# Attention stage of a fused attention and expert kernel: the products with V and with ones moved into one block at the end of their pair

## The chip, the cores and the metric

The kernel runs on one core of a Trainium2 chip. The metric is the device time of one execution in microseconds (us). The kernel before takes 3528.72 us, the median of three runs (3524.98 to 3530.72). TensorE is called PE, VectorE DVE, ScalarE ACT, GpSimd POOL, SyncE SP.

## What is computed

Sixteen sequences of 512 tokens with 256 features go through a layer norm, and two branches are added to the input: an attention block, and a feed-forward block with eight experts, to which tokens are assigned in a balanced way. The change touches the attention block only:

```python
h = layer_norm(x) * ln_scale + ln_bias
c_q, c_kv = h @ w_down_q.T, h @ w_down_kv.T          # 128 latents each
q, k, v = c_q @ w_up_q.T, c_kv @ w_up_k.T, c_kv @ w_up_v.T   # 16 heads of 64
q, k = rope(q), rope(k)
attn = softmax(q @ k.T / 8)
out = (attn @ v) @ w_out.T + residual
```

The assignment takes, expert by expert, the 1024 best remaining tokens by a score; the kernel finds the limit by a search over bits, whose steps are placed between the steps of the attention.

## The kernel before

**Stages.** A layer norm stage, the attention stage with the search of the assignment inside it, and the expert stage follow one another. The attention stage handles the sixteen sequences one behind the other, two to one turn of a loop. An even sequence is the first of its two, an odd one the second. In each sequence there are eight pairs of heads, numbered p = 0 to 7; a counter g numbers pairs over all sequences.

**The work of one pair.** The scores are kept transposed: keys on partitions, queries along the row, in four blocks of 128 keys (`kt`). For the softmax the row maxima are taken first, from a coarser product:

- `project` (L431 to L433, three matmuls each) makes the four rotated halves qA, qB, kA, kB of pair p+2 in the one bank `at_mixed`; DVE's `rotate` (L867) reads each out, times cosine or sine, and POOL adds the halves into `qr` (L986) and `kr` (L993).
- ACT's `rounded` and `rounded_k` round them to the reduced format of TensorE's fast mode (`at_qC`, `at_kA`, `at_kB`; three casts L658, L659, L662 for each of the two heads, and two casts L667). What the rounding leaves over, the remainder, is made on DVE by `k_rest` (L850, once for each head) and `q_rest` (L855), and on POOL by its own `q_rest` (L979).
- `maxima(j)`, j = 0 to 3 (L491, two matmuls), writes products of pair p+1 to the one buffer `at_maxima`. DVE's `reduce` (L859) takes the maxima from it, and `maxima(j+1)` waits until it has read. `maxima_rows` (L496) transposes the result into the same buffer, and DVE's `row_maxima` (L873) spreads it for use in the scores.
- `scores(kt)` (L508, L509, four matmuls) writes one of two buffers `at_ring`, and ACT takes the exponential from it (`exps`, L675) into `at_probs`, which holds two pairs.
- `times_v(kt)` (L519, four matmul passes of 64 columns' width) sums the products with V in `at_out`. `denominators` (L529, sixteen passes) multiplies with ones, again in `at_mixed`. DVE transposes the denominators (`den_rows`, L881), takes `reciprocals` (L885, L887) and multiplies (`normalise`, L894).

At the end of a sequence `out_pair` (L544) multiplies the eight results with the output weights, eight matmuls a pair, in the buffer `at_maxima`, and the next sequence begins with `values` (L431 to L433 into `at_ring`), which ACT copies out (L685), the scores 0 and 1 of its pair 0, and the first `maxima` of pair 1.

**Routing.** Ahead of the steps of a pair DVE does `route_first` (asks the count of tokens above some candidates), and behind them `route_second` (takes the answer). The sum over partitions is made by POOL (`sum_partitions`, L1000). There are thirteen such sums for each expert: in all eight pairs of an even sequence and in pairs 0 to 4 of an odd one. The last two sequences have none; there POOL stores the order of tokens.

**Order.** Each engine has its own instruction queue, written out by hand and carried out in order; the engines meet by semaphores. On POOL the order in a pair is the remainder of q, the sum over partitions, the sum for q, the sum for k. The one buffer `at_mixed` goes round in the order that `x_order` lists. In the kernel before, the products with V and with ones of pair p-1 stand among the steps of pair p: two `times_v` ahead of the scores, the denominators behind scores 0 and 1, the other two `times_v` behind the projections qA and kA. The last pair of a sequence has them between the output products of pairs 0 to 5 and those of pairs 6 and 7.

## Time and profile before

| | |
|---|---|
| median of three runs | 3528.72 us |
| profiled execution, its time | 3519.53 us |
| its span | 3517.5 us |
| mean granted TensorE clock, share of full speed | 0.968 |
| busy share of the span: PE, PE weight loads, DVE, ACT, POOL | 90%, 51%, 66%, 42%, 28% |
| DMA share from 200 to 2750 us | 0.03 |
| attention: first and last `maxima_rows` | 193.4 and 3001.2 us |

The profile lists instructions with their start and duration. A matmul's recorded duration runs over the next one's start, so the pace of PE is read from start to start, not from durations. An idle time in brackets is that of the engine just before the instruction, with what ended it. Rows with the granted clock show it as a share of 2.4 GHz.

### The profile page before, as it was taken

The page shows a single profiled execution, that of the slowest core. Times are in us where ns is not written, and L with a number is a line of the kernel's source. Part 1 is how long each engine was busy: PE and PEld are TensorE (multiplying, and loading weights), DVE is VectorE, ACT ScalarE, POOL GpSimd, SP SyncE. Part 2 cuts the span into 40 slices and gives each one's busy share as a digit, 9 for nine tenths or more (in the row PEclk, how much of TensorE's full clock was granted, in tenths as well). Part 3 has the DMA queues.
Part 4 walks back from the last instruction along what each step waited for, and adds up shares of the span by engine and source line. Part 5 has one row for each costly group of instructions (what it writes and reads, how often), then busy time and mean ns, then how long its engine had stood idle before and what let it go on. Part 6 is the DMA issues. An engine that isn't in the chain of part 4 may idle for free. (4 is left out here: it accounts for less than half of the span.)

```text
span 3517.5 us, 42077 instructions
## 1 busy us (share of the span) xinstructions
PE 3150.4 (90%) x13308; PEld 1782.4 (51%) x13308; DVE 2330.2 (66%) x3435; ACT 1471.8 (42%) x1959; POOL 977.2 (28%) x780
## 2 busy tenths in 40 slices
PE   4589998999999989999999899999999999698888
PEld 1244544454545444545454545454545454387777
DVE  4468585858575858585858576858585747366655
ACT  3444453535344535453535353535344444132222
POOL 2222221212131212221312131312221434354543
PEclk8689999999999999999999999999999999899999
DMA  6300000000000000000000000000000000323231
GB/s 221 131 1 7 13 7 13 7 13 7 13 7 13 7 13 7 13 7 13 7 13 7 13 7 13 7 13 7 13 7 12 7 13 1 93 81 104 79 105 37
DMA packets 77835, 100.94 MB, mean 29 GB/s; under 512 B 16688, under 2 KB 60592, under 8 KB 77360
## 3 DMA queue, kind: packets, MB, share of 16 engines
q1 hardware_dynamic: 67248, 72.97, 6.3%
q0 software_dynamic: 10368, 25.21, 2.2%
q8 instruction: 117, 1.92, 0.2%
q14 instruction: 102, 0.84, 0.1%
HBM read 64.57 MB, written 33.59 MB: 28 GB/s over the span
## 5 line engine op out<-in xcount | busy, mean ns | idle before, releaser
L675 ACT ACTIVATE at_probs<-at_ring 128x1024 f32<-128x1024 f32 x512 | 523.8, 1023 | 725.8 <-PE at_ring L509 722.7
L859 DVE TENSOR_REDUCE at_mx<-at_maxima 128x2 f32<-128x1024 f32 x512 | 621.0, 1213 | 47.0 <-PE at_maxima L491 34.2
L519 PE MATMUL at_out<-at_probs,at_V 128*64 128x512 f32 x2048 | 520.6, 610 | 11.3 <-DVE at_oT L894 11.3
L491 PE MATMUL at_maxima<-at_kA,at_qC 128*128 128x512 f32 x1024 | 379.6, 452 | 103.9 <-DVE at_kA L850 61.2
L529 PE MATMUL at_mixed<-at_probs,ones 128*64 128x512 f32 x2048 | 466.9, 598 | 0.0
L850 DVE TENSOR_TENSOR at_kA<-at_kr,at_kA 64x512 fp32r<-64x512 f32 x256 | 206.5, 806 | 335.4 <-ACT at_kA L662 325.2
L508 PE MATMUL at_ring<-at_qC,at_kA 128*128 128x512 f32 x1024 | 421.9, 412 | 1.4 <-ACT at_V L685 0.3
L986 POOL TENSOR_TENSOR at_qr<-at_rot 128x512 f32<-128x512 f32 x128 | 162.6, 1271 | 922.0 <-issue 604.4
L509 PE MATMUL at_ring<-at_qD,at_kB 72*128 72x512 f32 x1024 | 407.9, 398 | 0.0
L491 PEld LDWEIGHTS at_maxima<-at_kA,at_qC 128*128 128x128 f32 x1024 | 157.2, 191 | 453.6 <-DVE at_mx L859 226.5
L979 POOL TENSOR_TENSOR at_qD<-at_qr,at_qC 64x512 fp32r<-64x512 f32 x128 | 210.3, 1643 | 511.8 <-ACT at_kA L662 511.6
L881 DVE STREAM_TRANSPOSE at_den_t<-at_mixed 128x512 f32<-128x512 f32 x128 | 91.8, 717 | 386.1 <-PE at_mixed L529 384.0
L658 ACT CAST at_qC<-at_qr 64x512 fp32r<-64x512 f32 x256 | 158.0, 617 | 341.1 <-POOL at_qr L986 334.9
L529 PEld LDWEIGHTS at_mixed<-at_probs,ones 128*64 128x64 f32 x2048 | 137.1, 136 | 269.1 <-issue 269.1
L508 PEld LDWEIGHTS at_ring<-at_qC,at_kA 128*128 128x128 f32 x1024 | 194.8, 190 | 146.0 <-DVE at_qD L873 64.2
L544 PE MATMUL at_maxima<-at_wo,at_oT 128*128 128x256 f32 x1024 | 240.1, 394 | 30.2 <-DVE at_qD L873 30.2
L1240 PE MATMUL ff_ps_o<-ff_w,ff_hh 128*128 128x256 f32 x1536 | 210.5, 288 | 43.4 <-DVE ff_hh L1318 43.4
L685 ACT COPY at_V<-at_ring 128x1024 f32<-128x1024 f32 x64 | 64.9, 1015 | 430.6 <-PE at_ring L433 430.6
L544 PEld LDWEIGHTS at_maxima<-at_wo,at_oT 128*128 128x128 f32 x1024 | 196.6, 196 | 79.3 <-DVE at_qD L873 35.4
L1240 PEld LDWEIGHTS ff_ps_o<-ff_w,ff_hh 128*128 128x128 f32 x1536 | 201.9, 192 | 59.3 <-DVE ff_hh L1318 51.4
L519 PEld LDWEIGHTS at_out<-at_probs,at_V 128*64 128x64 f32 x2048 | 115.7, 135 | 222.1 <-issue 178.3
L509 PEld LDWEIGHTS at_ring<-at_qD,at_kB 72*128 72x128 f32 x1024 | 195.4, 191 | 39.4
(162 smaller groups left out, 4829.1 us busy)
## 6 DMA issues: line engine op xcount, KB each, us to landing
rows_scratch<-ln_zb SPq DMA_DIRECT2D x16, 1024.0 KB, 8.5
at_zr<-rows_scratch SPq DMA_DIRECT2D x32, 512.0 KB, 3.4
ff_raw<-in_w SPq DMA_DIRECT2D x16, 1024.0 KB, 8.2
ln_x<-in_x SPq DMA_DIRECT2D x16, 512.0 KB, 3.9
rows_scratch<-at_zr SPq DMA_DIRECT2D x16, 512.0 KB, 3.0
raw_wq<-in_wq SPq DMA_DIRECT2D x1, 1024.0 KB
raw_wk<-in_wk SPq DMA_DIRECT2D x1, 1024.0 KB
at_wo<-in_woT SPq DMA_DIRECT2D x1, 1024.0 KB
```

What stands on the lines that cost most here:

```text
L491: last = T.matmul(mb[:, i], qC[:, par, head, q * P:(q + 1) * P], kA[:, par, head], start=True, stop=True)
L508: T.matmul(slot[:, head], kA[:, par, head, keys], qC[:, par, head], start=True, stop=False)
L509: last = T.matmul(slot[:, head], kB[0:DH + MROWS, par, head, keys], qD[0:DH + MROWS, par, head], start=False, stop=True)
L519: last = T.matmul(po[head * DH:(head + 1) * DH], V[:, kt, h * DH:(h + 1) * DH], probs[:, p % 2, kt, head], start=(kt == 0), stop=(kt == TQ ...
L529: last = T.matmul(xb[head * DH:(head + 1) * DH], t["ones"][:, 0:DH], probs[:, p % 2, kt, head], start=(kt == 0), stop=(kt == TQ - 1))
L544: last = T.matmul(mb[:, q // 2, (q % 2) * D:(q % 2 + 1) * D], oT[:, p, q * P:(q + 1) * P], wo[:, p], start=(p == 0 and q % 2 == 0), stop=( ...
L675: A.activation(probs[:, p % 2, kt], ring[ring_local(b, "S", p, kt) % 2][:], ACT.Exp, scale=SCALE).then_inc(ring_read, 1)
L850: V_.tensor_tensor(kA[o, par, head], kr[s], kA[s, par, head].bitcast(F32), ALU.subtract).then_inc(alo_ready, 1)
L859: V_.tensor_reduce(mx[:, 2 * j:2 * j + 2], mb[:], AX.X, ALU.max, negate=True).then_inc(m_read, 1)
L979: G.tensor_tensor(qD[0:DH, p % 2, 0], qr[0:DH], qC[0:DH, p % 2, 0].bitcast(F32), ALU.subtract).then_inc(qlo_ready, 1)
L986: G.tensor_tensor(qr[:], rot[:, 0], rot[:, 1], ALU.add).then_inc(qr_ready, 1)
L1240: last = T.matmul(acc(q), xx, ww, start=(f == 0 and m == 0 and q % 2 == 0), stop=(f == NF - 1 and m == 2), skip_group_check=True)
```

## The change

On PE a pair now has its scores, maxima and projections first, without anything of the pair before: scores 0 and 1, maxima 0, qA, maxima 1, scores 2, qB, maxima 2, scores 3, kA, maxima 3, kB, `maxima_rows`. Behind them stands one block of the same pair: `times_v` 0 to 2, the denominators, `times_v` 3. Pair 0 gets such a block, and the last pair's block no longer stands between output products: all eight follow it. `x_order` puts the denominators of pair p last in pair p. On ACT all eight casts for pair p+1 stand ahead of the four exponentials of pair p, where casts and exponentials took turns. On DVE both `k_rest` and `q_rest` stand ahead of `den_rows` and the first reduction, and `normalise` comes behind the second reduction, where it was behind the fourth. POOL's and SP's queues are the same, and no operation is added or removed but an empty first part in pair 0.

```diff
@@ x_order
             for p in range(PAIRS):
-                order += [("den", p - 1)] if p else []
                 order += [(w, p + 2) for w in ("qA", "qB", "kA", "kB")] if p + 2 < PAIRS or kind != "odd_last" else []
                 order += [("list", j) for j in range(2) if LIST_AT.get((kind, j)) == p]
-            return order + [("den", PAIRS - 1)]
+                order += [("den", p)]
+            return order
@@ tensor queue
-                    if p:
-                        times_v(*prev, 0)
-                        times_v(*prev, 1)
                     scores(b, g, p, 0)
                     scores(b, g, p, 1)
-                    if p:
-                        denominators(b, xs, p - 1)
                     mxs(0)
                     proj("qA")
-                    if p:
-                        times_v(*prev, 2)
                     mxs(1)
+                    scores(b, g, p, 2)
                     proj("qB")
-                    scores(b, g, p, 2)
                     mxs(2)
+                    scores(b, g, p, 3)
                     proj("kA")
-                    if p:
-                        times_v(*prev, 3)
                     mxs(3)
-                    scores(b, g, p, 3)
                     proj("kB")
                     if nxt:
                         maxima_rows(g + 1)
...
                             earlier(xs, i, j)
+                    for kt in range(TQ - 1):
+                        times_v(b, g, p, kt)
+                    denominators(b, xs, p)
+                    times_v(b, g, p, TQ - 1)
 
                 g = PAIRS * b + PAIRS - 1
                 pe.wait_ge(m_rows, g + 1 if last else g + 2)
-                for p in range(PAIRS - 2):
-                    out_pair(b, p)
-                for kt in range(TQ - 1):
-                    times_v(b, g, PAIRS - 1, kt)
-                denominators(b, xs, PAIRS - 1)
-                times_v(b, g, PAIRS - 1, TQ - 1)
-                for p in (PAIRS - 2, PAIRS - 1):
+                for p in range(PAIRS):
                     out_pair(b, p)
@@ scalar queue
                         rounded(g + 1, p + 1, 0, done)
+                        rounded(g + 1, p + 1, 1, None)
+                        rounded_k(p + 1)
                     exps(b, g, p, 0)
-                    if nxt:
-                        rounded(g + 1, p + 1, 1, None)
                     exps(b, g, p, 1)
-                    if nxt:
-                        rounded_k(p + 1)
                     exps(b, g, p, 2)
@@ vector queue
                         k_rest(g + 1, p + 1, 0)
+                        k_rest(g + 1, p + 1, 1)
+                        q_rest(g + 1, p + 1)
                     if p:
                         den_rows(xs, g - 1, p - 1)
                     red(0)
-                    if nxt:
-                        k_rest(g + 1, p + 1, 1)
                     turn("qA")
                     if p:
                         reciprocals(xs, g - 1, p - 1)
                     red(1)
+                    if p:
+                        normalise(b, last, g - 1, p - 1)
                     turn("qB")
-                    if nxt:
-                        q_rest(g + 1, p + 1)
                     red(2)
                     turn("kA")
                     red(3)
-                    if p:
-                        normalise(b, last, g - 1, p - 1)
                     turn("kB")
```

TensorE's queue behind the scores 1 of a middle pair to its maxima 1, before (`at_ring` scores, `at_mixed<-at_probs,ones` denominators, `at_out` products with V, `at_maxima` maxima, `at_mixed<-at_cl` projections):

```order
L525 REGISTER_ALU
L529 MATMUL at_mixed<-at_probs,ones 64x512 x8
L482 REGISTER_ALU
L488 ISA
L491 MATMUL at_maxima<-at_kA,at_qC 128x512 x2
L469 REGISTER_ALU
L431 MATMUL at_mixed<-at_cl,at_wq 128x512
L432 MATMUL at_mixed<-at_cl,at_wq 128x512
L433 MATMUL at_mixed<-at_cl,at_wq 128x512
L519 MATMUL at_out<-at_probs,at_V 64x512 x2
L482 REGISTER_ALU
L491 MATMUL at_maxima<-at_kA,at_qC 128x512 x2
```

The same place in the changed kernel:

```order
L509 MATMUL at_ring<-at_qD,at_kB 128x512
L482 REGISTER_ALU
L488 ISA
L491 MATMUL at_maxima<-at_kA,at_qC 128x512 x2
L469 REGISTER_ALU
L431 MATMUL at_mixed<-at_cl,at_wq 128x512
L432 MATMUL at_mixed<-at_cl,at_wq 128x512
L433 MATMUL at_mixed<-at_cl,at_wq 128x512
L482 REGISTER_ALU
L491 MATMUL at_maxima<-at_kA,at_qC 128x512 x2
```

Between these two maxima now stands one projection alone.

The end of the pair on TensorE in the changed kernel, from `maxima_rows` to the next scores:

```order
L496 MATMUL at_maxima<-ident,at_mx 8x128
L519 MATMUL at_out<-at_probs,at_V 64x512 x4
L516 REGISTER_ALU
L519 MATMUL at_out<-at_probs,at_V 64x512 x2
L525 REGISTER_ALU
L526 REGISTER_ALU
L529 MATMUL at_mixed<-at_probs,ones 64x512 x8
L519 MATMUL at_out<-at_probs,at_V 64x512 x2
L503 REGISTER_ALU
L508 MATMUL at_ring<-at_qC,at_kA 128x512
```

Before, only the first of these rows with `at_out` stood between `maxima_rows` and the scores.

VectorE's queue from the first `k_rest` of a middle pair to the rotation of qA, before:

```order
L849 ISA
L850 TENSOR_TENSOR at_kA<-at_kr,at_kA 64x512
L878 REGISTER_ALU
L881 STREAM_TRANSPOSE at_den_t<-at_mixed 128x512
L858 ISA
L859 TENSOR_REDUCE at_mx<-at_maxima 128x2
L849 REGISTER_ALU
L850 TENSOR_TENSOR at_kA<-at_kr,at_kA 64x512
L863 REGISTER_ALU
L866 REGISTER_ALU
L867 TENSOR_TENSOR at_rot<-at_mixed,at_cos 128x512
```

and in the changed kernel (its lines lie 14 lower):

```order
L835 ISA
L836 TENSOR_TENSOR at_kA<-at_kr,at_kA 64x512
L835 REGISTER_ALU
L836 TENSOR_TENSOR at_kA<-at_kr,at_kA 64x512
L841 TENSOR_TENSOR at_qD<-at_qr,at_qC 64x512
L864 REGISTER_ALU
L867 STREAM_TRANSPOSE at_den_t<-at_mixed 128x512
L844 ISA
L845 TENSOR_REDUCE at_mx<-at_maxima 128x2
L849 REGISTER_ALU
L852 REGISTER_ALU
L853 TENSOR_TENSOR at_rot<-at_mixed,at_cos 128x512
```

Three remainders instead of one stand ahead of the first reduction; `normalise` (L894, now L880) stands behind the second reduction in the same way.

## Rows read from the trace of the kernel before

**Rows 1.** The page: busy time by engine; costliest groups, rounding casts.

```profile
PE 3150.4 (90%) x13308; PEld 1782.4 (51%) x13308; DVE 2330.2 (66%) x3435; ACT 1471.8 (42%) x1959; POOL 977.2 (28%) x780
...
L658 ACT CAST at_qC<-at_qr 64x512 fp32r<-64x512 f32 x256 | 158.0, 617 | 341.1 <-POOL at_qr L986 334.9
```

**Rows 2.** Timeline of PE, last sequence: start us, us, engine, line, op, [idle before].

```profile
2911.46 0.27 PE L496 MATMUL at_maxima<-ident,at_mx 128*8 128x128 f32 x1
...
2913.79 0.48 PE L508 MATMUL at_ring<-at_qC,at_kA 128*128 128x512 f32 x1
...
2915.84 3.65 PE L529 MATMUL at_mixed<-at_probs,ones 128*64 128x512 f32 x16
...
2929.66 0.27 PE L496 MATMUL at_maxima<-ident,at_mx 128*8 128x128 f32 x1
```

**Rows 3.** Timeline of DVE in the same pair.

```profile
2922.17 0.69 DVE L867 TENSOR_TENSOR at_rot<-at_mixed,at_cos 128x512 f32<-128x512 f32 x1
...
2923.69 1.19 DVE L859 TENSOR_REDUCE at_mx<-at_maxima 128x2 f32<-128x1024 f32 x1
...
2926.11 1.21 DVE L859 TENSOR_REDUCE at_mx<-at_maxima 128x2 f32<-128x1024 f32 x1
2927.36 0.69 DVE L867 TENSOR_TENSOR at_rot<-at_mixed,at_cos 128x512 f32<-128x512 f32 x1
2928.21 1.22 DVE L859 TENSOR_REDUCE at_mx<-at_maxima 128x2 f32<-128x1024 f32 x1 [0.17 <-PE at_maxima L491]
2929.36 0.68 DVE L894 TENSOR_TENSOR at_oT<-at_out,at_rec 128x512 f32<-128x512 f32 x1
2929.95 0.68 DVE L867 TENSOR_TENSOR at_rot<-at_mixed,at_sin 128x512 f32<-128x512 f32 x1
```

**Rows 4.** Timeline of PE, first maxima of sequence 7.

```profile
1454.67 0.73 PE L491 MATMUL at_maxima<-at_kA,at_qC 128*128 128x512 f32 x2 [1.43 <-DVE at_kA L850]
...
1456.72 1.22 PE L491 MATMUL at_maxima<-at_kA,at_qC 128*128 128x512 f32 x2 [0.62 <-DVE at_mx L859]
```

**Rows 5.** Windows of PE: stretch, its length, busy us (count), granted clock, DMA share, GB/s.

```profile
1456.00:1460.00 4.00, 3.11 (x7) 0.55 0.01 2
```

**Rows 6.** Timeline of PE, the ends of sequences 6 and 7.

```profile
1423.89 10.63 PE L544 MATMUL at_maxima<-at_wo,at_oT 128*128 128x256 f32 x48 [2.01 <-DVE at_qD L873]
1434.45 2.79 PE L519 MATMUL at_out<-at_probs,at_V 128*64 128x512 f32 x12
...
1441.47 3.87 PE L544 MATMUL at_maxima<-at_wo,at_oT 128*128 128x256 f32 x16
...
1602.25 12.31 PE L544 MATMUL at_maxima<-at_wo,at_oT 128*128 128x256 f32 x48 [2.01 <-DVE at_qD L873]
```

**Rows 7.** Timeline of POOL, pairs 1 and 2 of sequence 7.

```profile
1472.58 1.77 POOL L979 TENSOR_TENSOR at_qD<-at_qr,at_qC 64x512 fp32r<-64x512 f32 x1 [0.73 <-ACT at_kA L662]
1480.18 0.74 POOL L1000 PARTITION_ALL_REDUCE at_rt_tot<-at_rt_cnt  x1 [5.83 <-DVE at_rot L867]
...
1491.16 1.78 POOL L979 TENSOR_TENSOR at_qD<-at_qr,at_qC 64x512 fp32r<-64x512 f32 x1 [0.75 <-ACT at_kA L662]
```

**Rows 8.** Timeline of POOL, the first remainders of sequences 8 and 9.

```profile
1636.19 1.77 POOL L979 TENSOR_TENSOR at_qD<-at_qr,at_qC 64x512 fp32r<-64x512 f32 x1 [33.90 <-ACT at_kA L662]
...
1814.49 1.78 POOL L979 TENSOR_TENSOR at_qD<-at_qr,at_qC 64x512 fp32r<-64x512 f32 x1 [27.73 <-ACT at_kA L662]
```

**Rows 9.** Timeline of PE: last `maxima_rows` of sequences 8, 9; first of 9.

```profile
1780.44 0.27 PE L496 MATMUL at_maxima<-ident,at_mx 128*8 128x128 f32 x1
...
1824.63 0.27 PE L496 MATMUL at_maxima<-ident,at_mx 128*8 128x128 f32 x1
...
1959.64 0.27 PE L496 MATMUL at_maxima<-ident,at_mx 128*8 128x128 f32 x1
```

**Rows 10.** Timelines of PE and of DVE, sequence 7, behind pair 4.

```profile
1540.04 1.09 PE L445 MATMUL at_ring<-ident,at_zr 128*128 128x128 f32 x8
...
1549.61 0.69 DVE L850 TENSOR_TENSOR at_kA<-at_kr,at_kA 64x512 fp32r<-64x512 f32 x1 [0.24 <-DVE at_rt_work L796]
```

More of the change, by code:

```diff
@@ L554, in body @@
                     g = PAIRS * b + p
-                    prev = (b, g - 1, p - 1)
                     ahead = not last or p + 2 < PAIRS
```

## The prediction

> **What bounds the kernel now.** I read the busy shares first: PE is busy 90% of the span, DVE 66% [rows 1]. So PE looks like the bound; but a busy share does not say whether its pace is set by its own matmuls or by small waits between them. The timeline of one pair does. From one `maxima_rows` to the next a pair takes 18.20 us [rows 2], in the last sequence, where POOL has no sums over partitions. Eight matmuls of the scores take 2.05 us from start to start [rows 2], a little switching included, so one takes about 0.233 without it; a whole block of 32 passes with V and ones takes 7.02 us [rows 6]. A pair has 36 matmuls of the first kind (16 scores, 8 maxima, 12 projections), a small transpose (0.2) and such a block: 8.4 + 0.2 + 7.0 = 15.6 us. The missing 2.6 us are waits, above all of the maxima: the one buffer of maxima is written, reduced by DVE, and only then written again. Where nothing else stands between, this handshake takes 2.05 us from one `maxima` to the next [rows 4]. Every pair has four of them.
>
> The second thing to see is POOL. Its share is only 28% [rows 1], yet in a pair with a sum over partitions its queue goes round in 18.58 us (from 1472.58 to 1491.16), most of it idle in name: 5.83 us stand ahead of the sum alone [rows 7]. That is as long as PE's pair. PE waits for it through ACT's casts and DVE's `k_rest`. So in about 90 of the 128 pairs two engines are nearly level, and PE can't go much below 18.5 whatever is done to it.
>
> The third is the end of a sequence. PE waits 2.01 us there for `row_maxima` ahead of the output products, once in each of 15 sequences. Behind that wait the 48 output matmuls take 10.63 us in one sequence, 12.31 in the next [rows 6]. After such idle spells the granted clock is seen to fall: to 0.55 of full speed behind waits of 1.43 and 0.62 us [rows 4, 5], the matmuls then running at the lower of the two levels, 1.2 instead of 2.4 GHz. The 12.31 us are such a case, 1.68 us dearer. Five of the 15 sequences' ends have it, by the timeline's rows of the output products.
>
> **The change, part by part.**
>
> *A pair where POOL does not bind.* I follow the new order from the start of scores 0. Scores 0 and 1: 2.0. Maxima 0 and the start of its reduction, with, at the other end, the last reduction and the start of `maxima_rows`: one handshake, 2.05. First reduction to the rotation of qA: 1.25, the spacing of a reduction and a rotation; rotation, reciprocals, to the second reduction: 1.52; second reduction to `normalise`: 1.15; `normalise` to rotation of qB: 0.59 [rows 3]. Rotation to the third reduction: no row has this pair of neighbours; I take 0.6 like the last, between 0.5 and 0.7 (a rotation's duration is 0.68). Third to fourth reduction: 2.05, the handshake, as the rotation of kA between them fits in. `maxima_rows` to the block 0.2, the block 7.02 [rows 6]. Sum: 2.0 + 2.05 + 1.25 + 1.52 + 1.15 + 0.59 + 0.6 + 2.05 + 0.2 + 7.02 = 18.43 us, against 18.20 now. So the block saves three switches of TensorE to narrow matmuls and back (0.2 us each at the one of [rows 2]: 2.05 - 8 x 0.233), but the pieces that used to fill the handshakes are gone from between the maxima: of the 9.2 us from maxima 0 to `maxima_rows` PE issues only 28 x 0.233 = 6.5 us and idles 2.7, while DVE is nearly always at work there, and during the block it is DVE that idles. **+0.23 us a pair**, bounds -0.2 and +0.7 (four small spacings off by 0.1 each, in either direction).
>
> What the block covers: the casts, both `k_rest`, `q_rest`, `row_maxima` and the routing fit into its 7 us and the scores' 2, and the wait at `normalise` for the old block is gone. If they come late, the first reduction is late; that is the next item.
>
> *A pair where POOL binds.* Call Q the start of POOL's remainder. At Q the first head's cast is done. DVE's first reduction now also waits for the second head's three casts (3 x 0.62 [rows 1]), its `k_rest` and `q_rest` (0.7 each) and `den_rows` (0.7): 1.9 + 2.1 = 4.0 us behind Q. Before it was about 1.5 behind Q. Q itself moves on by 18.58 each pair in both kernels [rows 7], since nothing in POOL's queue has moved.
>
> *An even sequence*, counted from its first Q. Before: 1636.19 to the last `maxima_rows` at 1780.44, 144.25 us [rows 8, 9]. After: in pair 0 there is no `den_rows`, the first reduction starts at 3.3; three handshakes (2.05, 2.2 with the projection that ends late, 2.05) and 1.27 to `maxima_rows` make 10.9, where it took 10.14 before (1814.49 to 1824.63 [rows 8, 9]). PE idles there for over 1.6 us ahead of maxima 0 and some 2.5 behind qA; I expect the clock to fall, 1.7 us more: 12.6. Pair 1's first reduction then starts 10.0 later (0.2 + 7.02 + 2.0 + 0.78), at 22.6, and by POOL at 18.6 + 4.0, the same. Six more pairs: 6 x 18.43 = 110.6. From the last one's first reduction to `maxima_rows` 8.4. Two extras that are there before too: transposes of the next sequence, 1.1 [rows 10], and its latents, 12 x 0.233 = 2.8. Sum 22.6 + 110.6 + 8.4 + 3.9 = 145.5, **+1.3**.
>
> *An odd sequence.* Before 145.15 [rows 8, 9]. After: the same 145.5, and 0.9 for the matmuls of the two lists of the routing; behind pair 4 DVE's routing runs so long that its `k_rest` starts 9.6 us behind `maxima_rows` [rows 10], now with 2.8 us of remainders and `den_rows` ahead of the reduction: 12.4 against PE's 11.7, +0.7 to 0.8; ahead of it, behind pair 3, routing is as long, I take +1.0 (0 to 2). Sum 148.2, **+3.1**.
>
> *The last two sequences*, without POOL's sums: +0.7 and 1.7 in pair 0 of each, 13 pairs at +0.23 = 3.0: together **+7.8**; one of the two has the fallen clock already, so **+6** or so.
>
> *The ends.* The block of pair 7 now covers `row_maxima`: -2.01 for each of 15 sequences, **-30.2**. All eight output pairs follow; the last one's `normalise` is done within about 3 us behind the block, under 12 us of output matmuls, so no new wait. With the wait the five falls of the clock go: **-8.4**. The very end of the attention: no maxima there, nothing waits anew; 0, between -2 and +2.
>
> **Sum.** 7 even sequences x 1.3 = +9.1, 7 odd x 3.1 = +21.7, last two +6, ends -30.2 - 8.4: -1.8 us. Against the profiled execution's 3519.53 that is 3517.7; the median of the runs shown is 9.2 higher, so for runs like these 3528.72 - 1.8 = **3527 us**. What can be told from no change is some 0.2%, 7 us: I forecast no change. Its own range, from the per-pair bounds (-0.4 and +0.5 around the value, over 112 pairs, halved because POOL's pace binds in most): 3505 to 3555.
>
> **Rivals.**
>
> *1. The clock falls in every sequence more often, slower.* Mechanism: the idle times between maxima are now concentrated. Place: maxima 1 to `maxima_rows`. For it: idle spells of 1.43 and 0.62 us close together were followed by the lower level [rows 4, 5], and my own timetable has 0.9 and 0.7 close together in every pair, more in pairs 1 and 4 where the reduction comes late. Against: the pair of [rows 2] has waits too and runs at full speed. It decides where two idle spells like those of [rows 4] lie side by side. Price: 1.7 each [rows 6]. Once more in each of 15 sequences: +26, **3553 us**. In every pair: 112 x 1.7 = +190, **3717 us**. The Trainium skill (TensorE: Matmul & The Clock Gate, section on psum-queue depth-cycling) says that short idle spells between groups of matmuls, while buffers in PSUM go round, can make the clock go up and down and cost throughput. By that rule the second of these times would come out; the trace so far agrees only at sequence starts.
>
> *2. POOL sets the pace, faster.* If the 18.58 us of POOL's round hide the pairs' losses, and lateness of the reduction is made up within the next pair, the terms inside the sequences with sums vanish and the ends' gain stays: -38.6 + 6 = **3496 us**. For it: 18.58 is above 18.43. Against: the four microseconds behind Q, which I count once a sequence, and the routing's long stretches.
>
> *3. The handshakes are no limit, faster.* If the reductions keep ahead of PE, the 27 pairs without POOL's sums (two in each odd sequence and 13) come down toward the 15.6 us of their matmuls, 2.6 each, and the ends' gain stays: 3528.7 - 38.6 - 70 = **3420 us**. Against it stands 2.05 us in [rows 4].
>
> **Chances.** Forecast 0.38 (of it 0.22 within 7 us, 0.07 faster, 0.09 slower); rival 1 0.27 and 0.05; rival 2 0.22; rival 3 0.08. Faster by over 0.2%: 0.07 + 0.22 + 0.08 = 0.37. Same 0.22. Slower 0.09 + 0.32 = 0.41. The range holds the forecast and the near forms of rivals 1 and 2: 3490 to 3562; left out are rival 3, the far form of rival 1 and a rest.
>
> **What would show it.** A pair of the last sequence at 18.4 us between two `maxima_rows`; PE's waits for `at_mx` at maxima 1, 2, 3 and at `maxima_rows`, in sum some 2.5 us; no wait ahead of the first output products and 64 of them in a row, in 14.1 us; the first POOL remainder of a sequence 2 us earlier; rows with half clock at sequence starts alone. A pair at 18.2 or below proves the timetable wrong; half clock in middle pairs proves rival 1; sequences of equal length from first Q to last `maxima_rows`, rival 2.

## The result, and the profile after

The changed kernel takes 3567.49 us, the median of four runs (3563.58 to 3573.69), where the kernel before takes 3529.12 in four runs beside it. The ratio is 1.0112, interval 1.0095 to 1.013: **slower by 1.1%**, some 38 us. The forecast was 3527, and 3567 lies above its range. Its profiled execution has a span of 3565.0 us, 47.5 above the one before, at a mean granted clock of 0.956. The execution profiled before (3519.53 us) lies 9.6 us below its median and the changed one (3566.99) at its own, so some 9 of the 47.5 us come from which execution was profiled. In the changed file lines lie lower: by 14 on DVE (`k_rest` L836, `reduce` L845, `rotate` L853, `den_rows` L867), by 12 on ACT, by 16 on POOL (remainder L963, sum for q L970, sum over partitions L984).

The page's busy line, to be held against [rows 1]:

```profile
PE 3100.6 (87%) x13308; PEld 1864.6 (52%) x13308; DVE 2285.9 (64%) x3435; ACT 1458.9 (41%) x1959; POOL 978.5 (27%) x780
```

The work is the same, the shares fall: time went into waits. The list of waits (us in total, times, longest) of the changed kernel:

```profile
POOL at_qr L970 <- issue: 748.9, 91, 9.4
...
PE at_maxima L491 <- DVE at_mx L845: 102.8, 153, 2.2
...
PE at_mixed L431 <- DVE at_den_t L867: 95.4, 77, 2.1
```

and of the kernel before:

```profile
POOL at_qr L986 <- issue: 604.4, 86, 7.8
...
POOL at_qr L986 <- DVE at_rt_work L783: 38.7, 5, 8.0
```

POOL's sum for q is the first ordinary instruction behind each of the 91 sums over partitions. The list of before puts five of these 91 waits down to another releaser, so 604.4 + 38.7 = 643.1 us stand against 748.9: 106 us more, and the longest went from 8.0 to 9.4 us. PE's waits for reductions and for `den_rows` are 198 us in sum. A release by "issue" is time for which the profile shows no cause.

I cut the attention stage into pieces by the starts of `maxima_rows` and of POOL's remainder (Q). Means in us:

| piece | before | forecast | after |
|---|---|---|---|
| steady pair without a sum, last sequence | 18.17 | 18.43 | 18.27 |
| pairs 2 to 4, with a sum | 18.52 | 18.58 | 19.63 (median 19.37) |
| first Q of a sequence to its first `maxima_rows` | 10.1 to 12.0 | 12.6 | 12.3 to 13.7 |
| even sequence (without sequence 0), first Q to last `maxima_rows` | 144.1 | 145.5 (+1.3) | 152.0 (+7.9) |
| odd sequence, the same | 145.4 | 148.2 (+3.1) | 151.7 (+6.2) |
| last `maxima_rows` to the next sequence's first Q | 33.82 | -2.01 and the falls: -2.6 | 30.07 (-3.74) |

The last `maxima_rows` of all comes at 3046.4 instead of 3001.2, 45.2 us later: six even sequences 47.3, seven odd ones 43.7, sequence 0 6.4, the last two 4.0, the 15 ends -56.1. The pairs with a sum got dearer by far more than forecast, the pair without one did not.

**A pair with a sum.** POOL in sequence 7 of the changed kernel, against [rows 7]:

```profile
1515.56 1.79 POOL L963 TENSOR_TENSOR at_qD<-at_qr,at_qC 64x512 fp32r<-64x512 f32 x1 [0.76 <-ACT at_kA L650]
1523.08 0.49 POOL L984 PARTITION_ALL_REDUCE at_rt_tot<-at_rt_cnt  x1 [5.73 <-issue]
1532.42 1.26 POOL L970 TENSOR_TENSOR at_qr<-at_rot 128x512 f32<-128x512 f32 x1 [8.86 <-issue]
1533.65 1.26 POOL L977 TENSOR_TENSOR at_kr<-at_rot 128x512 f32<-128x512 f32 x1
1535.67 1.80 POOL L963 TENSOR_TENSOR at_qD<-at_qr,at_qC 64x512 fp32r<-64x512 f32 x1 [0.76 <-ACT at_kA L650]
```

DVE in the same pair:

```profile
1515.52 0.68 DVE L836 TENSOR_TENSOR at_kA<-at_kr,at_kA 64x512 fp32r<-64x512 f32 x1 [3.30 <-ACT at_kA L650]
...
1519.26 1.18 DVE L845 TENSOR_REDUCE at_mx<-at_maxima 128x2 f32<-128x1024 f32 x1
...
1523.12 0.68 DVE L880 TENSOR_TENSOR at_oT<-at_out,at_rec 128x512 f32<-128x512 f32 x1
1523.72 0.68 DVE L853 TENSOR_TENSOR at_rot<-at_mixed,at_sin 128x512 f32<-128x512 f32 x1
```

Read the two together as one ring. Q at 1515.56; the first reduction 3.70 us later; the end of qB's rotation at 1524.40, another 5.14; the sum for q at 1532.42, another 8.02; the next Q 3.25 after that. 3.70 + 5.14 + 8.02 + 3.25 = 20.11 us, which is the distance of the two Qs. The rotation of qB is what the sum for q waits for, and it now ends 0.83 us *behind* the end of the sum over partitions (1523.57). The kernel before, in the same place of the same sequence (POOL, then DVE):

```profile
1487.90 1.27 POOL L986 TENSOR_TENSOR at_qr<-at_rot 128x512 f32<-128x512 f32 x1 [6.98 <-issue]
```

```profile
1479.17 0.68 DVE L867 TENSOR_TENSOR at_rot<-at_mixed,at_sin 128x512 f32<-128x512 f32 x1
```

There the rotation ended at 1479.85, ahead of the sum (1480.18 to 1480.92, [rows 7]), and 6.98 us stood between the sum and the next instruction. So some 7 us of POOL behind each sum are there in both kernels; in the changed one they begin only when the rotation is over, and not when the sum is. What they are is told by the sequencer's rows at the source line of the sum for q, over the whole run before and after:

```profile
L986 POOLq MODIFY_POOL_CONFIG  x182: 11/83/83, 212.0 to 2609.8; - x182
```

```profile
L970 POOLq MODIFY_POOL_CONFIG  x182: 11/11/83, 213.5 to 2655.5; - x182
```

182 changes of POOL's configuration, two for each of 91 sums. Their starts in the two pairs above (number, duration in ns, first and last start in us), before and after:

```profile
L986 POOLq MODIFY_POOL_CONFIG  x2: 83/83/83, 1480.9 to 1480.9; - x2
```

```profile
L970 POOLq MODIFY_POOL_CONFIG  x2: 11/11/11, 1524.6 to 1524.6; - x2
```

In the kernel before they stand at the end of the sum (1480.92), and the sum for q comes 6.98 us behind that. In the changed kernel they stand 1.0 us behind the end of the sum (1523.57) and 0.2 behind the end of the rotation (1524.40), and the sum for q comes 8.02 behind the rotation. I read this so: the sum over partitions belongs to other code than the ordinary instructions, and POOL loads code at each switch, 5.8 us ahead of the sum and 7 to 8 behind it. I call the second one the load. The Trainium skill (GPSIMD Engine Reference, section 2.1, Instruction dispatch) says that the first call of freshly loaded code pays about 6 us for the load, with no instruction visible in the profile. The trace agrees for the way to the sum (5.73 here, 5.83 in [rows 7]); the way back measures 7.0 in the median of 91 in the kernel before (6.7 to 8.0).

**The end of a sequence.** PE at the end of sequence 6, against [rows 6]:

```profile
1446.23 0.27 PE L496 MATMUL at_maxima<-ident,at_mx 128*8 128x128 f32 x1 [0.16 <-DVE at_mx L845]
1446.44 2.79 PE L519 MATMUL at_out<-at_probs,at_V 128*64 128x512 f32 x12
1449.07 3.60 PE L529 MATMUL at_mixed<-at_probs,ones 128*64 128x512 f32 x16
1452.50 1.03 PE L519 MATMUL at_out<-at_probs,at_V 128*64 128x512 f32 x4
1453.46 14.08 PE L544 MATMUL at_maxima<-at_wo,at_oT 128*128 128x256 f32 x64
```

The 2.01 us ahead of the output products are gone, and 64 of them run through in 14.08 us, in all sequences.

**The pair without a sum, and the clock.** PE's `maxima_rows` in the last sequence, and windows of PE (stretch, length, busy us and count, granted clock):

```profile
2955.92 0.27 PE L496 MATMUL at_maxima<-ident,at_mx 128*8 128x128 f32 x1 [0.26 <-DVE at_mx L845]
...
2967.07 0.73 PE L491 MATMUL at_maxima<-at_kA,at_qC 128*128 128x512 f32 x2 [0.62 <-DVE at_mx L845]
...
2969.81 0.73 PE L491 MATMUL at_maxima<-at_kA,at_qC 128*128 128x512 f32 x2 [0.38 <-DVE at_mx L845]
...
2974.18 0.27 PE L496 MATMUL at_maxima<-ident,at_mx 128*8 128x128 f32 x1 [0.26 <-DVE at_mx L845]
```

```profile
2955.92:2974.18 18.26, 16.91 (x69) 1.00 0.02 1
1527.63:1548.54 20.91, 18.25 (x70) 0.92 0.01 2
1508.27:1527.63 19.36, 17.12 (x69) 1.00 0.00 0
```

```profile
1539.50 0.50 PE L431 MATMUL at_mixed<-at_cl,at_wq 128*128 128x512 f32 x1 [2.03 <-DVE at_den_t L867]
```

Without a sum 18.26 us. With a sum 19.36 us at the full 2.4 GHz: that loss is no matter of the clock. The pair behind it is 1.55 longer again, with a stretch at 0.50 (1.2 GHz) inside, behind the last row's wait of 2.03 us for `den_rows`. By the trace's record of the granted clock the attention stage has 32 stretches at 0.50, 143 us in all: one in pair 0 of every sequence, as forecast, 15 in later pairs and one at the stage's end. The kernel before had 12, 58 us in all: six in pairs 0, five at ends of sequences and one other. Ahead of 12 of the changed kernel's 15 PE had just waited 1.35 to 2.03 us for `den_rows` at the projection qA; on DVE that instruction now stands behind all three remainders.

### The profile page after: what moved, and what is told of

Read it like the earlier page. It is cut to its first block and busy times, and to the rows that moved or that the text cites. A ratio compares the mean times of both kernels' runs of the same rounds, so it can differ in the third digit from the quotient of the medians.

```text
span 3565.0 us, 41979 instructions
## 1 busy us (share of the span) xinstructions
PE 3100.6 (87%) x13308; PEld 1864.6 (52%) x13308; DVE 2285.9 (64%) x3435; ACT 1458.9 (41%) x1959; POOL 978.5 (27%) x780
## 5 line engine op out<-in xcount | busy, mean ns | idle before, releaser
L663 ACT ACTIVATE at_probs<-at_ring 128x1024 f32<-128x1024 f32 x512 | 509.5, 1019 | 591.2 <-PE at_ring L509 591.2
L845 DVE TENSOR_REDUCE at_mx<-at_maxima 128x2 f32<-128x1024 f32 x512 | 617.1, 1205 | 73.9 <-PE at_maxima L491 72.4
L836 DVE TENSOR_TENSOR at_kA<-at_kr,at_kA 64x512 fp32r<-64x512 f32 x256 | 231.3, 903 | 475.4 <-ACT at_kA L650 471.3
L519 PE MATMUL at_out<-at_probs,at_V 128*64 128x512 f32 x2048 | 491.1, 600 | 0.0
L970 POOL TENSOR_TENSOR at_qr<-at_rot 128x512 f32<-128x512 f32 x128 | 162.6, 1270 | 1038.8 <-issue 748.9
L508 PE MATMUL at_ring<-at_qC,at_kA 128*128 128x512 f32 x1024 | 434.8, 425 | 0.9 <-ACT at_V L673 0.3
L509 PE MATMUL at_ring<-at_qD,at_kB 72*128 72x512 f32 x1024 | 420.3, 410 | 0.0
L963 POOL TENSOR_TENSOR at_qD<-at_qr,at_qC 64x512 fp32r<-64x512 f32 x128 | 213.9, 1671 | 455.9 <-ACT at_kA L650 455.6
L491 PEld LDWEIGHTS at_maxima<-at_kA,at_qC 128*128 128x128 f32 x1024 | 176.7, 200 | 294.6 <-DVE at_mx L845 172.5
L529 PEld LDWEIGHTS at_mixed<-at_probs,ones 128*64 128x64 f32 x2048 | 147.1, 137 | 292.4 <-issue 292.4
L519 PEld LDWEIGHTS at_out<-at_probs,at_V 128*64 128x64 f32 x2048 | 136.0, 137 | 237.9 <-issue 220.7
L544 PE MATMUL at_maxima<-at_wo,at_oT 128*128 128x256 f32 x1024 | 225.3, 381 | 0.0
L853 DVE TENSOR_TENSOR at_rot<-at_mixed,at_cos 128x512 f32<-128x512 f32 x256 | 177.0, 691 | 63.2 <-PE at_mixed L433 57.2
L544 PEld LDWEIGHTS at_maxima<-at_wo,at_oT 128*128 128x128 f32 x1024 | 193.2, 190 | 38.6 <-issue 13.0
```

Source lines behind the costliest of these rows:

```text
L491: last = T.matmul(mb[:, i], qC[:, par, head, q * P:(q + 1) * P], kA[:, par, head], start=True, stop=True)
L508: T.matmul(slot[:, head], kA[:, par, head, keys], qC[:, par, head], start=True, stop=False)
L509: last = T.matmul(slot[:, head], kB[0:DH + MROWS, par, head, keys], qD[0:DH + MROWS, par, head], start=False, stop=True)
L519: last = T.matmul(po[head * DH:(head + 1) * DH], V[:, kt, h * DH:(h + 1) * DH], probs[:, p % 2, kt, head], start=(kt == 0), stop=(kt == TQ ...
L529: last = T.matmul(xb[head * DH:(head + 1) * DH], t["ones"][:, 0:DH], probs[:, p % 2, kt, head], start=(kt == 0), stop=(kt == TQ - 1))
L544: last = T.matmul(mb[:, q // 2, (q % 2) * D:(q % 2 + 1) * D], oT[:, p, q * P:(q + 1) * P], wo[:, p], start=(p == 0 and q % 2 == 0), stop=( ...
```

## The experiments

Theory A: the load behind a sum starts only when the next ordinary instruction's own wait is over; with qB's rotation late, it lies on the ring POOL, ACT, DVE, POOL. Rivals: B, idle time of PE and falls of the clock make the loss; C, the order on DVE or ACT delays the reductions, and POOL only follows. Ratios are to runs of the kernel before on the same chip; "middle pair" is the mean of pairs 2 to 4 of sequences 1 to 13, "gap" the median idle time of POOL behind a sum.

**Taking the load out of the ring.** Behind each sum stands one POOL instruction on a scratch tile of its own that waits for nothing:

```diff
                 G.partition_all_reduce(tot[:, 0:width], cnt[:, 0:width], P, RADD).then_inc(rt_total, 1)
+                G.tensor_tensor(primed[:, 2:3], primed[:, 0:1], primed[:, 1:2], ALU.add)
```

In the changed kernel (a_primed):

> The changed kernel with one added POOL instruction, a sum of two columns of one element on an own small tile, right behind each sum over partitions (L984) and without any wait. Theory A (after the sum over partitions POOL needs some 7 us before its next ordinary instruction, and that time starts only once this instruction's wait for the rotation of qB is over, which the change has made later than the end of the sum): the added instruction has no wait, so the 7 us start at once; the gap from the end of L984 to L970 falls from 8.2 to about 7.2 us, a middle pair with such a sum from 19.3 to about 18.6, over 84 such pairs some -60 us, so 3500 to 3515 us. Theory B (the falls of the clock in middle pairs make the loss): no change beyond 0.3%, the gap stays, 3560 to 3570. Theory C (the remainders ahead of the first reduction are late by themselves): no change either.

In the kernel before (b_primed):

> Control: the kernel before with the same added POOL instruction. Theory A: there the rotation of qB is over before the sum over partitions ends, so nothing starts earlier; no change or up to 0.3 us a pair dearer, 3525 to 3550 us. If it gains by over 0.3%, the added instruction does something else than theory A says.

a_primed: 3502.42 us, 0.9926 (0.9907 to 0.9944), 65 us below the changed kernel and 27 below the one before. Middle pair 18.65; the sum for q starts 7.28 us behind the sum over partitions, where the changed kernel has 8.18. b_primed: 3531.22, 1.001 (0.9998 to 1.0023), nothing. POOL and DVE of a_primed, one pair of sequence 7:

```profile
1503.71 0.18 POOL L987 TENSOR_TENSOR at_primed<-at_primed 128x1 f32<-128x1 f32 x1 [7.44 <-issue]
1503.87 1.26 POOL L972 TENSOR_TENSOR at_qr<-at_rot 128x512 f32<-128x512 f32 x1
...
1515.28 0.49 POOL L986 PARTITION_ALL_REDUCE at_rt_tot<-at_rt_cnt  x1 [6.03 <-issue]
```

```profile
L987 POOLq MODIFY_POOL_CONFIG  x182: 82/83/83, 212.6 to 2597.7; - x182
```

The changes of configuration, and the load with them, now stand ahead of the added instruction, which takes 0.18 us, and the sum for q follows at once. An instruction that was only added makes the kernel 1.8% faster where theory A says so, and changes nothing where the rotation was early anyway. C is excluded as the main cause, since DVE and ACT kept their order; of B the falls in the middle pairs go too (17 stretches are left, 16 of them in pair 0), so those were a consequence: PE's waits for `den_rows` fell from 95.4 to 43.6 us. At 1.55 each 14 falls are up to 22 of the 65 us, by the one pair measured.

**Making the wait late in the kernel before.** The same thing from the other side: the sum for q waits for the next rotation (kA's) as well, nothing else is changed.

```diff
-                        sum_q(x_at(xs, ("qB", p + 2)), g + 2)
+                        sum_q(x_at(xs, ("kA", p + 2)), g + 2)
```

> The kernel before with one wait moved: POOL's sum for q (L986) waits for the rotation of kA instead of that of qB, so it is allowed some 2.5 us later; nothing else is changed. The rotation of kA ends about 1.2 us behind the end of the sum over partitions. Theory A: the 7 us start there; from POOL's remainder to that rotation 9.4, then 7.0, then the two sums and the cast 3.2: a middle pair with a sum over partitions takes 19.6 instead of 18.5, pairs without one stay at 18.2; +80 to +100 us, 3610 to 3630. A theory by which POOL needs its 7 us behind the end of the sum over partitions whatever it waits for: the rotation is long over when they end, no change.

And with the added instruction (b_late_primed):

> The same moved wait, with the added POOL instruction behind the sum over partitions that waits for nothing. Theory A: the 7 us run while the rotation of kA is still waited for; no loss is left, middle pairs 18.5 to 18.8, 3525 to 3545 us. If the later wait itself costs, it is like the run without the instruction, 3610 to 3630.

b_late: 3643.47, 1.0329 (1.0309 to 1.0349), 13 us over the expected range; gap 8.57, middle pair 20.05, pair without a sum 18.17 as before. b_late_primed: 3529.76, 1.0011 (1.0001 to 1.0022). POOL and DVE of b_late in one pair:

```profile
1569.14 0.49 POOL L1000 PARTITION_ALL_REDUCE at_rt_tot<-at_rt_cnt  x1 [5.94 <-issue]
1578.45 1.27 POOL L986 TENSOR_TENSOR at_qr<-at_rot 128x512 f32<-128x512 f32 x1 [8.82 <-issue]
```

```profile
1570.11 0.69 DVE L867 TENSOR_TENSOR at_rot<-at_mixed,at_cos 128x512 f32<-128x512 f32 x1
```

The rotation that is waited for ends at 1570.80, 7.65 us ahead of the sum for q. With the added instruction:

```profile
1506.56 0.49 POOL L1002 PARTITION_ALL_REDUCE at_rt_tot<-at_rt_cnt  x1 [5.98 <-issue]
1514.51 0.18 POOL L1003 TENSOR_TENSOR at_primed<-at_primed 128x1 f32<-128x1 f32 x1 [7.46 <-issue]
1514.66 1.26 POOL L988 TENSOR_TENSOR at_qr<-at_rot 128x512 f32<-128x512 f32 x1
```

So a wait for something 2.6 us later (the rotation of qB ended at 1568.23), 1.2 behind the end of the sum, costs 118 us against the kernel before, and an instruction of 0.18 us gives 114 of them back. With b_primed that is a two by two table (wait early or late, added instruction or not) in which only one corner is slow.

The single sums say the same. Where the rotation that is waited for ends behind the sum, the sum for q follows that rotation by 7.40 us in the mean of 90 sums of the changed kernel (rotation 0.84 late), by 7.29 in b_late (1.27 late) and by 7.40 in a_act_before below (3.62 late, so 11.03 behind the sum). Where it ends ahead of the sum, as in 82 of the 91 in the kernel before, the sum for q follows the sum over partitions by 7.00. Theory A is shown.

**How long is the ring? Moving single DVE instructions.** If the ring sets the pace of the changed kernel, each DVE instruction taken from between Q and qB's rotation should be worth its own 0.6 to 0.7 us in a pair. `normalise` behind the third reduction (a_norm_mid):

```diff
                     red(1)
-                    if p:
-                        normalise(b, last, g - 1, p - 1)
                     turn("qB")
                     red(2)
+                    if p:
+                        normalise(b, last, g - 1, p - 1)
```

> The changed kernel with normalise moved on DVE from ahead of the rotation of qB to behind the third reduction; the rotation of qB ends 0.6 us earlier, TensorE's queue is the same. Theory A: POOL's round gets 0.6 us shorter, a middle pair with a sum 19.3 to 18.7, 84 x 0.6 = -50 us, so 3510 to 3525. Pairs without a sum stay at 18.27. Theory B: no change, 3560 to 3570. Theory C: no change.

`den_rows` ahead of the remainders, which wait for casts (a_den_first):

```diff
                     route_first(i, xs, last_two, PAIRS * odd + p)
+                    if p:
+                        den_rows(xs, g - 1, p - 1)
                     if nxt:
...
-                    if p:
-                        den_rows(xs, g - 1, p - 1)
                     red(0)
```

> The changed kernel with den_rows moved on DVE ahead of both k_rest and q_rest; the first reduction starts 0.7 us sooner behind POOL's remainder. Theory A: everything behind it, the rotation of qB too, comes 0.7 us earlier, a middle pair with a sum 19.3 to about 18.6, -55 us, 3508 to 3520. Theory B: TensorE's waits for den_rows (95 us in the page) shrink, so fewer falls of the clock, up to -20 us by that, 3545 to 3565. Theory C: -0.7 x 84 too, as A; it tells A and C together from B.

Both together with the added instruction (a_prim_mid_1st):

> The changed kernel with all three cures together: the added POOL instruction, normalise behind the third reduction, den_rows ahead of the remainders. Theory A: the added instruction already starts the 7 us at the end of the sum, so POOL's own round (18.6) is left and the other two add little there; den_rows first takes away PE's waits at qA and some falls of the clock: 3485 to 3500 us, at most 20 better than the added instruction alone (3502). If the gains added up (-65, -40, -51) it would be 3410, and theory A would be wrong.

a_norm_mid: 3527.16, 0.999 (0.9977 to 1.0004), 2 us above the expected range; middle pair 18.97, -0.66. a_den_first: 3516.6, 0.9959 (0.9944 to 0.9974); middle pair 18.85, -0.78. Each is worth about its duration (0.68 and 0.71), as a ring has it. a_prim_mid_1st: 3496.21, 0.9901 (0.9883 to 0.992); middle pair 18.47. Once the load is out of the ring the two moves are worth only 6 to 9 us more (by the medians, by the ratios): the gains don't add, since a middle pair is then within 0.15 us of a pair without a sum (18.32).

**Undoing one engine's part.** ACT in the order of before, the rest as changed (a_act_before):

```diff
                         rounded(g + 1, p + 1, 0, done)
-                        rounded(g + 1, p + 1, 1, None)
-                        rounded_k(p + 1)
                     exps(b, g, p, 0)
+                    if nxt:
+                        rounded(g + 1, p + 1, 1, None)
                     exps(b, g, p, 1)
+                    if nxt:
+                        rounded_k(p + 1)
                     exps(b, g, p, 2)
```

> The changed kernel with ScalarE's casts and exponentials taking turns as before (one part undone). The second head's casts then come behind an exponential, and everything on DVE behind k_rest comes 1 to 2 us later behind POOL's remainder. Theory A (POOL's next instruction starts some 7 us behind the rotation of qB where that is later than the sum): a middle pair with a sum goes from 19.3 to 20.3 or more, pairs without one stay near 18.3, in all +85 to +165 us, 3650 to 3735 us. Theory B (the clock): no more than +20. Had POOL a round of its own, as the prediction had it (18.6), a pair would be 18.6 + at most the once-per-sequence delay: +15 to +30 us.

This missed by far: 3966.03, 1.1226 (1.1202 to 1.1251). Pairs without a sum went to 22.6 us too, and they were expected to stay. ACT and PE in the last sequence show why:

```profile
3369.78 1.02 ACT L663 ACTIVATE at_probs<-at_ring 128x1024 f32<-128x1024 f32 x1 [5.90 <-PE at_ring L509]
3370.83 0.61 ACT L646 CAST at_qC<-at_qr 64x512 fp32r<-64x512 f32 x1
...
3372.09 0.61 ACT L650 CAST at_kA<-at_kr 64x512 fp32r<-64x512 f32 x1
```

```profile
3370.52 0.63 PE L491 MATMUL at_maxima<-at_kA,at_qC 128*128 128x512 f32 x2
3374.71 0.79 PE L431 MATMUL at_mixed<-at_cl,at_wq 128*128 128x512 f32 x1 [3.56 <-DVE at_den_t L869]
```

The second head's casts stand behind the first exponential, which waits for scores 0, and scores 0 now stand behind the whole block. Idle 5.90 us, ACT starts them only 2.3 us into the scores; DVE's remainders follow, `den_rows` follows them, and PE stands 3.56 us. Behind that the clock falls (127 stretches at 0.50, mean 0.898). My expectation had priced the loop through POOL and overlooked this one. So of the change's parts ACT's is no candidate for the loss: without it the block would cost far more.

DVE in the order of before, the rest as changed (a_dve_before: `k_rest` 1, `q_rest` and `normalise` back in their old places):

> The changed kernel with VectorE's order as before (k_rest of the second head behind the first reduction, q_rest behind the rotation of qB, normalise behind the fourth reduction). Theory A: the rotation of qB is no longer late for POOL and the 7 us start at the end of the sum; but the two remainders and normalise now stand in the chain of reductions that sets the pair: 18.27 + 0.7 + 0.1 + 0.4 = 19.5 us in every pair, with or without a sum; 84 pairs +0.2 and 27 pairs +1.2: 3600 to 3620 us. Theory B: fewer or more falls decide, no change of pairs without a sum.

3574.57, 1.012 (1.0098 to 1.0142). PE in its last sequence:

```profile
3000.74 0.27 PE L496 MATMUL at_maxima<-ident,at_mx 128*8 128x128 f32 x1 [0.36 <-DVE at_mx L845]
...
3020.26 0.27 PE L496 MATMUL at_maxima<-ident,at_mx 128*8 128x128 f32 x1 [0.36 <-DVE at_mx L845]
```

19.5 us, as worked out, with a sum (19.50) and without: here DVE's queue between the maxima sets the pace, and the gap behind the sum is short (7.43). The total came out 25 us below the expected range. Much of that is pair 0: from the first Q to the first `maxima_rows` it takes 11.1 us in the mean, where the changed kernel has 12.9, and the expectation had not priced it. There are 11 stretches at 0.50, mean clock 0.970. The DVE part of the change is worth 1.2 us in a pair without a sum, and is eaten up by POOL's ring in one with a sum.

**The ends alone.** The kernel before, with only the last pair's block ahead of the wait for `row_maxima` (b_ends):

```diff
                 g = PAIRS * b + PAIRS - 1
-                pe.wait_ge(m_rows, g + 1 if last else g + 2)
-                for p in range(PAIRS - 2):
-                    out_pair(b, p)
                 for kt in range(TQ - 1):
...
                 times_v(b, g, PAIRS - 1, TQ - 1)
-                for p in (PAIRS - 2, PAIRS - 1):
+                pe.wait_ge(m_rows, g + 1 if last else g + 2)
+                for p in range(PAIRS):
                     out_pair(b, p)
```

> The kernel before with one part of the change alone: the last pair's products with V and with ones stand ahead of all output products, as in the changed kernel. All theories: the wait of 2.01 us for row_maxima goes in 15 sequences and the falls of the clock behind it; -30 to -39 us, 3490 to 3499 us. If it gains much less, the ends' term was mis-sized and the loss inside the sequences is smaller than thought.

3474.94 us, 0.9839 (0.982 to 0.9859): **faster than both kernels**, and more than expected. The piece between sequences is 30.31 instead of 33.82, -3.5 in each of 15, 53 us. Middle pairs take 18.61 us, even sequences 145.2 and odd ones 145.6, where before had 18.52, 144.1 and 145.4.

**The ends, with the early casts and remainders** (be_rests: b_ends, all casts ahead of the exponentials, both `k_rest` and `q_rest` ahead of `den_rows`, `normalise` as before), and with the added instruction (be_rests_primed):

> The kernel before with the ends' part (3475 us) and the early casts and early remainders (ScalarE and VectorE), but TensorE's products left where they were between the maxima, and normalise where it was. Theory A and the timetable: VectorE's two remainders leave the chain of reductions, so pairs without a sum come to 17.5 to 17.9; in pairs with a sum the first reduction comes 4.0 us behind POOL's remainder, the rotation of qB 4.6 later, then 7.0 and 3.2: 18.8, where they took 18.6. So -27 x 0.5 and +84 x 0.2: 3470 to 3485 us. If the early remainders alone made the loss of the change, 3510 or more.

> The kernel of be_rests (3572 us) with the added POOL instruction behind the sum over partitions. Theory A: the loss of be_rests against b_ends (3475) is POOL's 7 us behind the late rotation of qB, and clock falls in the waits that this makes; with the added instruction a pair with a sum comes back to POOL's own 18.6 us and one without stays at 17.5: 3455 to 3490 us. If the falls come from the early remainders by themselves (maxima 1 waits for a reduction that starts 4.0 us behind POOL's remainder), at least half of the loss stays: over 3520 us.

be_rests missed: 3572.16, 1.0131 (1.0114 to 1.0148). PE in its last sequence:

```profile
2987.03 0.27 PE L496 MATMUL at_maxima<-ident,at_mx 128*8 128x128 f32 x1
...
3004.53 0.27 PE L496 MATMUL at_maxima<-ident,at_mx 128*8 128x128 f32 x1
```

17.50 us without a sum, as forecast and the shortest of all; but 20.09 with one, where 18.8 was expected, with `normalise` out of the ring. be_rests_primed: 3499.83, 0.9923 (0.9903 to 0.9943), middle pair 18.76: the added instruction takes back 72 us, but the kernel ends 10 us above its expected range and 25 above b_ends. It has 32 stretches at 0.50, be_rests 52, b_ends 15. PE's waits for `den_rows` at the projection qA are 133 us in be_rests (110 times, up to 2.3) and 105 in be_rests_primed, against 8 in b_ends; most falls in later pairs stand behind such a wait. That this makes the 25 us is likely but not shown: no run takes the wait from the falls, or moves `den_rows` alone in these kernels.

## Why the prediction was wrong

**The failed step** is this one: "Q itself moves on by 18.58 each pair in both kernels [rows 7], since nothing in POOL's queue has moved." The queue had not moved, but what it waits for had: POOL's sum for q waits for qB's rotation, and the prediction's own timetable moved that rotation. Counted from Q it has the first reduction at 4.0 (measured 3.70) and the rotation 4.5 us behind that (it starts 4.46 behind it), so it ends near 9.2; [rows 7] put the end of the sum at 8.3 behind Q. That the rotation would come last could be worked out before the run. That 7 us of load start anew from there could not be read from [rows 7], where the gap is shown ahead of the sum only; the row behind it, 6.98 released by "issue", was in the trace, and the prediction takes no account of it. Instead of 18.58 a round took 19.4 us in the median and 20.1 in the pair shown. In a_primed, without the load in the ring, even sequences take 147.2 and odd ones 147.7 us, against forecasts of 145.5 and 148.2.

Point by point, by the prediction's own terms:

- **Pair without a sum**, +0.23: measured +0.10 (18.27 against 18.17). The sign is right and the size small, as forecast. PE's waits there show at maxima and `maxima_rows`, in sum 1.26 us where 2.5 were expected, so the idle part was over-counted and PE's own part under-counted.
- **First reduction 4.0 behind Q**: 3.7 measured. Right, but counted once a sequence, and it came in each pair with a sum, through the ring.
- **Pair 0**, 12.6 with a fall of the clock: 12.3 to 13.7, a fall in all sixteen. Right.
- **Even and odd sequences**, +9.1 and +21.7 in sum: measured +53.7 (47.3 and sequence 0's 6.4) and +43.7. Here are the missing 67 us, of which some 9 are there because the execution profiled before lay that far below its median; a_primed takes back 65.
- **Last two**, +6: +4.0.
- **Ends**, -38.6: measured -56.1. The mechanism is right (2.01 gone, falls gone), the size was 17.5 too small. From odd to even sequences a further wait vanished, 10.4 us in sum, told of below.
- **Sum**: -1.8 forecast, +45.2 at the last `maxima_rows`, the three misses being +67 - 2 - 17.5.

**Rival 1** (the clock) came true in part: the prediction's sign for it, half clock in middle pairs, was there, with 15 stretches. All but one went with the load, so they were a consequence of the ring and not the cause, and a pair at full clock throughout still took 19.36 us.
The Trainium skill (TensorE: Matmul & The Clock Gate, section on psum-queue depth-cycling) tells of a kernel in which short idle times of PE between groups of matmuls, frequent while banks of PSUM are cycled through, made the clock go back and forth. The pair of 18.26 us above has idle times of 0.62, 0.38 and 0.26 and is at 1.00 throughout, so the trace agrees only where longer waits stand, as the 2.03 us above.
**Rival 2** (POOL sets the pace, faster) had the right engine and the wrong sign: it took POOL's round as fixed. **Rival 3** is refuted by the 18.27.

## What to carry to other kernels

When an engine's queue is said to be unchanged, check what each of its waits is released by: a hidden cost (here 7 us behind each sum over partitions) can start when the wait ends, and not when the engine becomes free. Where POOL goes from such a sum back to ordinary instructions, put one that waits for nothing in between; here it cost 0.18 us and took the load off the ring. And of a change with several parts try each alone: the part for the ends makes 1.6%, and the rest of this change gave back more than that.

## What was not expected of the hardware

- A gap of 7.0 us stands on POOL behind a sum over partitions and 5.86 ahead of it (medians of 91), about 13 us of each round of 18.58. With the added instruction at once behind the sum, the sum for q follows in 7.2 to 7.3; without it the gap grows with the lateness of the sum for q's wait, to 11.03 in the mean of a_act_before.
- At the turn of the loop, ahead of even sequences, PE stood in the kernel before (first row, ahead of sequence 2), and doesn't in the changed one (second), where 64 output products are queued ahead of it:

```profile
552.39 0.49 PE L431 MATMUL at_ring<-at_wv,at_cl 128*128 128x512 f32 x1 [1.81 <-issue]
```

```profile
558.74 0.54 PE L431 MATMUL at_ring<-at_wv,at_cl 128*128 128x512 f32 x1
```

It is six such waits, 10.4 us in sum, and so the greater part of the further gain of the ends; b_ends and the changed kernel share it. What makes PE stand there wasn't tried; the row names no releaser.
